# A graph attention kernel whose gathers set the pace: rows staged ahead, work in the first gather moved further behind its inputs, longer buffer rings

## The chip, the core and the metric

The kernel runs on one core of a Trainium2 chip. The metric is the device time of one execution in microseconds (us). The times shown are the median of three runs, and one profiled execution gives the trace. TensorE is PE in the rows (its weight load PEld), VectorE is DVE, ScalarE is ACT, GpSimd is POOL and SyncE is SP.

## What is computed

N = 6250 nodes with 256 features, E = 200000 edges sorted by destination. The core of the reference:

```python
def gat_layer(x, W, a_l, a_r, b, src, dst, num_nodes):
    z = (x @ W).reshape(num_nodes, heads, d)
    e = el[src] + er[dst]                       # el, er: z against a_l, a_r
    e = jnp.where(e > 0, e, NEG_SLOPE * e)
    m = jax.ops.segment_max(e, dst, num_segments=num_nodes)
    ex = jnp.exp(e - m[dst]); s = jax.ops.segment_sum(ex, dst, num_segments=num_nodes)
    out = jax.ops.segment_sum(z[src] * (ex / s[dst])[:, :, None], dst, num_segments=num_nodes)
    return out + b[None, :, :]
...
x = x + gat(relu(gat(xn))) + mix(xn)            # 2 heads, then 1; xn = layernorm(x)
x = x + ffn(layernorm(x))                       # 8 experts, all of them, weighted
```

`mix` is an attention by second-order features: per head of 32 channels it sums keys, products of key pairs and values over all nodes, then reads these sums with the features of each query.

## The kernel before, in words

The work runs in seven stages, one after another, each in a block that ends with a barrier over all engines.

1. `first_stage` (L151): the edges are loaded and put in steps of 128 edges, so that no step crosses a block of 128 destination nodes (1612 steps, run as 1616). POOL loads rows of edge numbers by indirect DMA (L264, L269); VectorE compares the rows of L269 with each node in five groups of ten to find the node's first edge (L440 to L446). POOL may refill one of the two group buffers only when VectorE has counted it (`s_u`). Meanwhile ScalarE, TensorE and SP run a loop over the 50 node tiles: normalise (L540), transpose (L478), copy (L545), project (L486), copy z (L552), store z in `ztab` (L314). The z copies go through two buffers, `zs`. SP first stores all of X in `xtab` (L308) and then serves the z stores.
2. `edge_softmax` "a" (L583): POOL writes `er` of each node to its first edge (L618, 50 indirect DMAs). In 101 units of 16 steps, VectorE makes a one-hot of the low source bits (L726), TensorE multiplies it by the table of scores (64 matmuls, L675 and L678), VectorE takes the maximum (L731). Then come scans over the edges and the exponentials.
3. `gather_and_sum` (L910): for each of 1616 steps POOL gathers 128 rows of `ztab` (L890) into one of 16 buffers `G`, ScalarE scales them (L978), TensorE multiplies them by a one-hot of destinations (L1024), VectorE adds the result to the block's sum in `acc` (L1117). VectorE makes the one-hots for eight steps at a time (L874). One round is 32 steps; with each of 49 rounds goes one node tile of the key sums of `mix`: its transposes, projections, norms, features (L157) and key sums (L1034, L1042).
4. `second_projection` (L1445): a loop over the 50 tiles like that of the first stage, with VectorE making the input (L1489, L1493) and copying the scores (L1497).
5. `edge_softmax` "b", one head, 6. `gather_and_mix` (L1210), the same 1616 steps on the second z, with the queries of `mix`, and 7. `experts`.

What sets the order: every engine's list of instructions is written by hand, and an engine takes its list in order. Semaphores are counts; `gated` is a wait with a count of its own. The gather has these rings: POOL may run up to 16 steps ahead of ScalarE and is let on eight steps at a time; ScalarE may run up to 16 steps ahead of TensorE, also by eights; TensorE runs up to three steps ahead of VectorE (`NB`, two in the second gather). Inside a round, work for the node tile is put behind step n by tests such as `if n == 9`. The head of POOL's list of a half ring:

```python
gated(pool, "pool", s_gs, t * RING + HALF * (n // HALF + 1))
pool.indirect_dma_start(G[n][:, :], None, ztab, bass.IndirectOffsetOnAxis(
    ap=idx[:, slot, first + n:first + n + 1], axis=0)).then_inc(s_row[n], 16)
```

and of the key sums on TensorE, which wait for the features that VectorE forms behind step 4h + 1:

```python
if n % 4 == 3:
    key_sums(i, n // 4)          # waits for s_kf, features of head n // 4
```

## Time and profile before

| | us |
|---|---|
| median of 3 runs | 6188.66 |
| lowest and highest | 6186.13, 6193.89 |
| the profiled execution | 6194.51 |
| its span in the profile | 6192.8 |

| engine | busy us | share of the span |
|---|---|---|
| TensorE | 5052.3 | 82% |
| VectorE | 3648.0 | 59% |
| GpSimd | 3294.8 | 53% |
| ScalarE | 2807.0 | 45% |

The profiled execution lies 5.85 us above the median, 1.7 us of it outside its span. The shares of busy time are means over stages that have different limits, so they say little by themselves: each stage has to be read alone, by windows of its own. "Idle before" in a group of the profile is the time that the engine stood still just ahead of those instructions, and the arrow names what ended it.

### The profile page before, as it was taken

To read this page: it belongs to the slowest core of one execution; us is meant where nothing else is said; L and a number is where in the kernel's file an instruction comes from. 1 tells how busy PE (TensorE), PEld (TensorE's weight loads), DVE (VectorE), ACT (ScalarE), POOL (GpSimd) and SP (SyncE) were. 2 spreads that over 40 slices of the span, in tenths; PEclk is the share of its full clock that TensorE was granted. 3 is DMA by queue.
4 is the path that set the end of the run, shared out by engine and by line. 5 is a ranking of instruction groups with operands and counts; after the bars stand their busy time and mean duration, and the time that the engine had idled before them with its cause. 6 is when DMAs were issued, how large, how long until landed. Compare 5 with 4: busy or idle time off the path is not lost. (4 is left out here: it accounts for less than half of the span.)

```text
span 6192.8 us, 139785 instructions
## 1 busy us (share of the span) xinstructions
PE 5052.3 (82%) x33189; PEld 3603.0 (58%) x33189; DVE 3648.0 (59%) x7430; ACT 2807.0 (45%) x6867; POOL 3294.8 (53%) x3539
## 2 busy tenths in 40 slices
PE   5794777777787777759588888888888879999999
PEld 3693444434444444338466666666566648888888
DVE  5788677676766767648766556665555644222222
ACT  4001555555555555520255555555555534444443
POOL 4401777777777777712377777777777740000000
PEclk8896999999999999989799999999999979999999
DMA  6651333333333333338333433333333350000000
GB/s 214 142 182 65 105 110 109 110 111 111 110 109 110 110 110 110 108 73 274 109 115 114 115 113 114 115 114 114 115 115 113 114 156 5 7 5 7 5 7 6
DMA packets 291871, 627.78 MB, mean 101 GB/s; under 512 B 80805, under 2 KB 159267, under 8 KB 291688
## 3 DMA queue, kind: packets, MB, share of 16 engines
q0 software_dynamic: 160832, 428.90, 24.3%
q1 hardware_dynamic: 116660, 195.13, 9.6%
q10 hardware_dynamic: 14328, 3.14, 0.7%
q8 instruction: 23, 0.38, 0.0%
q14 instruction: 28, 0.23, 0.0%
HBM read 582.03 MB, written 44.88 MB: 101 GB/s over the span
## 5 line engine op out<-in xcount | busy, mean ns | idle before, releaser
L890 POOL DMA_INDIRECT g_row<-ztab,g_idx x1616 | 1544.6, 956 | 487.3 <-issue 428.0
L890 POOL DMA_INDIRECT w_row<-ztab,w_idx x1616 | 1531.1, 947 | 486.5 <-issue 428.6
L1350 PE MATMUL w_ps<-w_scaled,w_onehot 128*128 128x257 f32 x3232 | 1128.2, 441 | 348.6 <-ACT w_scaled L1282 232.9
L978 ACT ACTIVATE g_scaled<-g_row,ex 128x128 f32<-128x128 f32 x3232 | 1086.4, 393 | 663.7 <-DMA g_row<-ztab,g_idx 634.3
L1282 ACT ACTIVATE w_scaled<-w_row,ex 128x256 f32<-128x256 f32 x1616 | 812.9, 508 | 861.0 <-DMA w_row<-ztab,w_idx 856.4
L1024 PE MATMUL g_ps<-g_scaled,g_onehot 128*128 128x258 f32 x3232 | 1012.9, 427 | 213.8 <-DVE acc L1117 100.4
L1426 DVE TENSOR_TENSOR acc<-acc,w_ps 128x257 f32 x1616 | 682.2, 422 | 762.9 <-PE w_ps L1350 678.4
L1024 PEld LDWEIGHTS g_ps<-g_scaled,g_onehot 128*128 128x128 f32 x3232 | 594.3, 203 | 779.4 <-ACT g_scaled L978 437.1
L1117 DVE TENSOR_TENSOR acc<-acc,g_ps 128x258 f32 x1616 | 683.7, 423 | 564.5 <-PE g_ps L1024 377.7
L1350 PEld LDWEIGHTS w_ps<-w_scaled,w_onehot 128*128 128x128 f32 x3232 | 531.3, 203 | 676.6 <-ACT w_scaled L1282 541.9
L1034 PE MATMUL g_pK<-g_KF,g_vpad 128*33 128x512 f32 (+2 forms) x800 | 458.1, 658 | 217.8 <-DVE g_KF L157 216.3
L1729 DVE SCALAR_TENSOR_TENSOR acc<-f_pY,f_wt,acc 128x256 f32 (+1 forms) x392 | 172.1, 480 | 787.1 <-PE f_pY L1880 786.7
L1805 ACT ACTIVATE f_h<-f_pH,f_add,f_mul 128x256 f32<-128x256 f32 (+1 forms) x800 | 404.7, 557 | 465.6 <-PE f_pH L1859 464.9
L1337 PEld LDWEIGHTS w_qY<-KVS,w_QT 128*128 128x128 f32 x3136 | 397.8, 191 | 25.3 <-ACT w_QT L1302 12.7
L1337 PE MATMUL w_qY<-KVS,w_QT 128*128 128x33 f32 x3136 | 385.4, 267 | 0.0
L1859 PE MATMUL f_pH<-f_h,f_w 128*128 128x256 f32 (+1 forms) x1600 | 375.2, 377 | 2.9 <-ACT f_h L1805 2.3
L1859 PE MATMUL f_pH<-f_xT,f_w 128*128 128x256 f32 (+1 forms) x1600 | 375.0, 378 | 0.9 <-issue 0.9
L1880 PE MATMUL f_pY<-f_wo,f_h 128*128 128x256 f32 x1568 | 373.8, 381 | 0.4 <-ACT f_h L1805 0.4
L1859 PEld LDWEIGHTS f_pH<-f_xT,f_w 128*128 128x128 f32 x1600 | 302.3, 191 | 42.0 <-issue 1.2
L1859 PEld LDWEIGHTS f_pH<-f_h,f_w 128*128 128x128 f32 x1600 | 296.0, 190 | 46.8 <-issue 9.4
L1880 PEld LDWEIGHTS f_pY<-f_wo,f_h 128*128 128x128 f32 x1568 | 293.4, 190 | 46.6 <-issue 9.0
L1323 PE MATMUL w_qT<-ident,w_QF 128*128 128x128 f32 x1764 | 285.7, 287 | 9.8 <-DVE w_QF L157 9.2
(432 smaller groups left out, 6389.7 us busy)
## 6 DMA issues: line engine op xcount, KB each, us to landing
l_loa<-src_lo_d SPq DMA_DIRECT2D x101, 512.0 KB
l_lob<-src_lo_d SPq DMA_DIRECT2D x101, 512.0 KB
g_row<-ztab,g_idx POOLq DMA_INDIRECT x1616
w_row<-ztab,w_idx POOLq DMA_INDIRECT x1616
xtab<-acc SPq DMA_DIRECT2D x1, 6400.0 KB, 22.4
ztab<-zs SPq DMA_DIRECT2D x50, 128.0 KB, 1.8
g_x<-xtab SPq DMA_DIRECT2D x50, 128.0 KB
ztab<-z_zs SPq DMA_DIRECT2D x50, 128.0 KB
```

Of the source, the lines that this page charges most:

```text
L890: pool.indirect_dma_start(G[n][:, :], None, ztab, bass.IndirectOffsetOnAxis(ap=idx[:, slot, first + n:first + n + 1], axis=0)).then_inc(s_ ...
L978: ins = act.activation(GS[:, m, h * w:h * w + w], G[m][:, h * w:h * w + w], ACT.Copy, scale=T["ex"][:, bass.ds(at + n, 1), h])
L1024: pe.matmul(ps[n % NB][:, :], OH[:, m, :], GS[:, m, :], start=True, stop=True).then_inc(s_mm, 1)
L1034: pe.matmul(pK[h % BANKS][0:rows, :], values, KF[:, h % KEPT * MAIN:(h % KEPT + 1) * MAIN], start=False, stop=False, skip_group_check=True ...
L1117: dve.tensor_tensor(to, to, ps[n % NB][:, :], ALU.add).then_inc(s_add, 1)
L1282: act.activation(GS[:, m, 0:C], G[m][:, :], ACT.Copy, scale=T["ex"][:, bass.ds(at + n, 1), 0]).then_inc(s_gs, 1)
L1337: mm = pe.matmul(flat[:, h * V1:(h + nh) * V1], QT[:, g % 3, c % 4, :], rhs, start=False, stop=c == CH - 1, skip_group_check=True)
L1350: pe.matmul(ps[n % NB][:, :], OH[:, m, :], GS[:, m, :], start=True, stop=True).then_inc(s_mm, 1)
L1426: dve.tensor_tensor(to, to, ps[n % NB][:, :], ALU.add).then_inc(s_add, 1)
L1805: ins = act.activation(h[:, e % 2, c, 0:tiles * P], p[e % 2][:, c, 0:tiles * P], ACT.Relu, bias=add[:, layer, k:k + 1], scale=mul[:, layer ...
L1859: mm = pe.matmul(p[e % 2][:, m, 0:tiles * P], w[:, e, c, m * P:m * P + P], h_of(c), start=c == 0, stop=c == 1)
L1880: mm = pe.matmul(pY[e % 2][:, u, :], h2[:, e % 2, c, u * P:u * P + P], wo[:, e, c, :], start=c == 0, stop=c == 1)
```

## The change

It has five parts.

- Staged steps. POOL, done with the writes of `er` in each softmax, gathers some steps' rows ahead into `acc`, whose contents are dead then, eight steps to a chunk in a ring of six chunks. ScalarE's queue stores each chunk to a new table in HBM (`rows_a`, `rows_b`). These are the steps 7 and 15 of every 16 in softmax "a" (202 steps) and step 15 of every 16 in "b" (101). In the gathers POOL leaves these steps out, and SP loads their rows with plain DMAs into the same `G` buffers, each when its buffer's last rows have been scaled.
- Places in the first gather. A head's key sum moves from behind step 4h + 3 to 4h + 5, the last head's into the next round; the side sums from 6 to 19; the transposes of a tile from 9 to 25 of the round before, their copy from 12 to 4; the projections from 14 and 17 to 6 and 11; the root from 23 to 30; VectorE's parts accordingly.
- The first stage. z goes through six buffers (two `zs` and four in `KVS`), the z stores stand ahead of the store of X, which is cut in five, and the loop is written out. VectorE counts group 0 ahead of its copies of the turned edges and group 1 behind the starts.
- The second projection. z goes through ten buffers, and the loop is written out.
- The loop of ScalarE's loads in the softmaxes is written out, with the chunk stores between units: chunk k behind unit 29 + 27k/8 in "a", 41 + 5k in "b".

```diff
+CHUNK = 8
+CHUNKS = 6
+AHEAD = {"a": ((7, 15), 29, 27), "b": ((15,), 41, 40)}
...
 first_stage, SP
-                sp.dma_start(xtab[0:NT * P, :].rearrange("(k p) c -> p k c", p=P), X[:, :, :]).then_inc(s_x0, 16)
-                with sp.Fori(0, PAIRS) as i:
-                    for u in range(2):
-                        sp.wait_ge(s_zc, i * 2 + (u + 3))
-                        sp.dma_start(ztab[bass.ds(i * (2 * P) + u * P, P), :], zs[:, u, :]).then_inc(s_zd[u], 16)
+                for j in range(NT):
+                    sp.wait_ge(s_zc, j + 1)
+                    sp.dma_start(ztab[j * P:(j + 1) * P, :], zs[j % ZS]).then_inc(s_zd[j % ZS], 16)
...
+                    if j in range(19, 19 + 6 * parts, 6):
...
 first_stage, VectorE
+                count(0, J[0])
                 for k in range(JS):
                     a, b = 2 * k, min(2 * k + 2, JT)
...
+                count(1, J[0])
+                ch.link(dve.tensor_tensor(T["ends"][:, :], dx[:, 2:2 + COLS], dx[:, 1:1 + COLS], ALU.not_equal))
...
 edge_softmax, POOL
+                    for k, chunk in enumerate(chunks):
+                        if k >= CHUNKS:
+                            pool.wait_ge(s_away[k % CHUNKS], k // CHUNKS * 16)
+                        for j, at in enumerate(chunk):
+                            pool.indirect_dma_start(acc[:, k % CHUNKS * CHUNK + j, 0:C], None, ztab, bass.IndirectOffsetOnAxis(
+                                ap=T["src_of"][:, at:at + 1], axis=0)).then_inc(s_ahead[k % CHUNKS], 16)
...
 edge_softmax, ScalarE's queue
+                    def store_rows(k):
+                        size, at = len(chunks[k]), k % CHUNKS * CHUNK
+                        act.wait_ge(s_ahead[k % CHUNKS], (k // CHUNKS * CHUNK + size) * 16)
+                        act.dma_start(D["rows" + L][k * CHUNK * P:(k * CHUNK + size) * P, :].rearrange("(j p) c -> p j c", p=P),
+                                      acc[:, at:at + size, 0:C]).then_inc(s_away[k % CHUNKS], 16)
...
+                    away = {begin + pace * k // 8: k for k in range(len(chunks))}
+                    for u in range(UNITS):
+                        load_far(u)
+                        if u in away:
+                            store_rows(away[u])
...
 gather_rows, POOL
+            if n not in AHEAD[L][0]:
+                pool.indirect_dma_start(G[n][:, :], None, ztab, bass.IndirectOffsetOnAxis(
...
+def load_rows(sp, gated, rows, G, s_gs, s_row, i, n, L):
...
+    gated(sp, "sp", s_gs, i * ROUND + (n + 1))
+    sp.dma_start(G[n % RING][:, :], rows[at, :]).then_inc(s_row[n % RING], 16)
...
 gather_and_sum, ScalarE
                         if n == 4:
...
-                        if n == 12:
-                            act.wait_ge(s_t, i + 2)
+                            act.wait_ge(s_t, i + 1)
                             gated(act, "act", s_q, i * 2 + 2)
                             act.copy(xT[:, :, :], pT[:, :, :]).then_inc(s_xt, 1)
-                        if n == 23:
+                        if n == 30:
                             act.wait_ge(s_n2, i + 1)
                             act.activation(rt[:, :], nrm[:, :, :].rearrange("p a h -> p (a h)"), ACT.Sqrt).then_inc(s_rt, 1)
...
 gather_and_sum, TensorE
-                    if n % 4 == 3:
-                        key_sums(i, n // 4)
-                    if n == 6:
-                        gated(pe, "pe", s_kf, i * 9 + 2)
+                    if n % 4 == 1 and n > 1:
+                        key_sums(i, n // 4 - 1)
+                    if n == 19:
+                        gated(pe, "pe", s_kf, i * 9 + 11)
...
 gather_and_sum, VectorE
-                    if n == 26:
+                    if n == 27:
                         dve.wait_ge(s_rt, i + 2)
...
 second_projection, ScalarE
+                    if j >= Z2:
+                        act.wait_ge(s_zd[j % Z2], j // Z2 * 16)
+                    act.copy(zs[:, j % Z2, :], pZ[j % 2][:, 0:C]).then_inc(s_zc, 1)
```

SP's list in the first stage, before, from the end of the small loads to the stores of X (`acc`) and z (`zs`):

```order
L301 DMA gat_bias<-in_L_gnn_b_dram 128x256
L303 DMA block_of_d<-e_bri 128x13
L305 DMA block_of<-block_of_d 1x1664
L308 DMA xtab<-acc 128x50x256
L309 DMA qtab<-acc 128x256
L310 UNCONDITIONAL_BRANCH
L310 ISA
L314 ISA
L314 DMA ztab<-zs 128x256
```

and now:

```order
L311 DMA gat_bias<-in_L_gnn_b_dram 128x256
L313 DMA block_of_d<-e_bri 128x13
L315 DMA block_of<-block_of_d 1x1664
L318 DMA ztab<-zs 128x256 x2
L318 DMA ztab<-KVS 128x256 x2
L321 DMA er<-same 128x1664
L318 DMA ztab<-KVS 128x256 x2
L318 DMA ztab<-zs 128x256 x2
L325 DMA er<-same 128x1664
L318 DMA ztab<-KVS 128x256 x4
```

The z stores have moved ahead of every store of X, and the zero-fills of `er`, which stood far ahead, are now between them.

POOL's list from the softmax "a" into the first gather, before:

```order
L618 DMA er<-elr,first_edge 212992x2 x50
L622 DMA l_inita<-terms,first_dst 128x4
L614 UNCONDITIONAL_BRANCH
L82 ISA
L961 UNCONDITIONAL_BRANCH
L881 COPY g_idx<-src_of 128x32
L896 UNCONDITIONAL_BRANCH
L896 ISA
L112 ISA
L890 DMA g_row<-ztab,g_idx 128x256 x8
```

and now:

```order
L639 DMA er<-elr,first_edge 212992x2 x50
L646 DMA acc<-ztab,src_of 128x256 x202
L649 DMA l_inita<-terms,first_dst 128x4
L635 UNCONDITIONAL_BRANCH
L93 ISA
L1021 UNCONDITIONAL_BRANCH
L916 COPY g_idx<-src_of 128x32
L932 UNCONDITIONAL_BRANCH
L932 ISA
L123 ISA
L926 DMA g_row<-ztab,g_idx 128x256 x7
```

202 gathers stand now behind the writes of `er` and ahead of the load of the scans' start (`l_inita`), and each half ring of eight steps issues seven.

TensorE's list in a round of the first gather, before, from its third step (`g_ps` is a step's product, `g_pK` a key sum):

```order
L1024 MATMUL g_ps<-g_scaled,g_onehot 128x258
L112 REGISTER_ALU
L1023 REGISTER_ALU
L1024 MATMUL g_ps<-g_scaled,g_onehot 128x258
L112 REGISTER_ALU
L112 ISA
L1034 MATMUL g_pK<-g_KF,g_vpad 33x512
L112 REGISTER_ALU
L1023 REGISTER_ALU
L1024 MATMUL g_ps<-g_scaled,g_onehot 128x258
```

and now, from its first step:

```order
L1086 MATMUL g_ps<-g_scaled,g_onehot 128x258
L123 REGISTER_ALU
L1085 REGISTER_ALU
L1086 MATMUL g_ps<-g_scaled,g_onehot 128x258
L123 ISA
L1111 MATMUL g_pK<-g_KF,g_vpad 99x512
L123 REGISTER_ALU
L1085 REGISTER_ALU
L1086 MATMUL g_ps<-g_scaled,g_onehot 128x258
L123 REGISTER_ALU
```

The last head's key sum of the tile before stands behind the second step, and this tile's first head, whose features VectorE forms behind that step, no longer follows the fourth step but the sixth.

## Rows read from the trace of the kernel before

**Rows 1.** Windows by stage: busy of PE, PEld, DVE, ACT, POOL; clock, DMA share, GB/s.
```profile
588.00:2648.00 2060.00, 1620.16 (x5344) 841.85 (x5344) 1446.61 (x3292) 1134.76 (x3381) 1557.05 (x1666) 0.94 0.38 109
3026.00:5063.00 2037.00, 1679.01 (x8916) 1232.18 (x8916) 1221.44 (x2465) 1087.06 (x2253) 1542.26 (x1667) 0.94 0.40 114
```

**Rows 2.** Groups by line: the gathers on POOL, busy, mean ns, idle by releaser.
```profile
L890 POOL DMA_INDIRECT g_row<-ztab,g_idx x1616 | 1544.6, 956 | 487.3 <-issue 428.0 <-ACT g_scaled L978 52.1 <-POOL g_idx L881 7.2
L890 POOL DMA_INDIRECT w_row<-ztab,w_idx x1616 | 1531.1, 947 | 486.5 <-issue 428.6 <-ACT w_scaled L1282 49.9 <-POOL w_idx L881 8.0
```

**Rows 3.** Waits (us in total, times, longest us): POOL's idle before each gather stage.
```profile
POOL g_idx L881 <- POOLq L83: 333.8, 1, 333.8
POOL w_idx L881 <- POOLq L83: 198.1, 1, 198.1
```

**Rows 4.** Timeline of VectorE: last scores and first scan of each softmax.
```profile
505.84 3.69 DVE L801 TENSOR_TENSOR_SCAN l_P10a<-same,l_inita,l_erca 128x1664 f32<-128x1664 f32 x1 [0.54 <-PEq L614]
...
2982.00 3.68 DVE L801 TENSOR_TENSOR_SCAN l_P10b<-same,l_initb,l_ercb 128x1664 f32<-128x1664 f32 x1 [0.53 <-PEq L614]
```

**Rows 5.** Windows, tile er alone: POOL's row writes beside the score units.
```profile
204.00:253.00 49.00, 37.99 (x35) 0.93 0.61 184
2780.00:2826.00 46.00, 35.95 (x34) 0.92 0.78 244
```

**Rows 6.** Groups by line: VectorE's one-hot of a score unit.
```profile
L726 DVE TENSOR_SCALAR l_picka<-l_loa,l_owna 128x2048 bf16<-128x2048 bf16 x101 | 75.5, 747 | 10.1 <-DMA l_loa<-src_lo_d 10.1
```

**Rows 7.** Windows: DMA in the score units and where it is fullest.
```profile
253.00:490.00 237.00, 236.83 (x5192) 233.91 (x5190) 201.53 (x163) 0.00 (x0) 0.65 (x1) 1.00 0.53 182
2806.00:2960.00 154.00, 141.98 (x5197) 137.15 (x5192) 134.81 (x164) 0.00 (x0) 17.56 (x16) 1.00 0.82 280
20.00:25.00 5.00, 1.59 (x45) 1.60 (x46) 4.86 (x5) 0.00 (x0) 0.00 (x0) 1.00 1.09 351
35.00:40.00 5.00, 0.00 (x0) 0.00 (x0) 4.33 (x12) 0.00 (x0) 0.00 (x0) 1.00 1.01 423
```

**Rows 8.** Waits of PE and ACT on VectorE inside the first gather.
```profile
PE g_pK L1034 <- DVE g_KF L157: 216.3, 262, 2.3
ACT g_rt L996 <- DVE g_nrm L1156: 133.2, 44, 7.4
```

**Rows 9.** Timeline of VectorE, last 48 steps of the first gather.
```profile
2605.14 0.42 DVE L1117 TENSOR_TENSOR acc<-acc,g_ps 128x258 f32 x1
...
2646.66 0.42 DVE L1117 TENSOR_TENSOR acc<-acc,g_ps 128x258 f32 x1 [0.33 <-DVE acc L1117]
```

**Rows 10.** DMA issues: SP's load of one 128-row tile.
```profile
w_x<-xtab SPq DMA_DIRECT2D x49, 128.0 KB, 2.4
```

**Rows 11.** Timeline of the first stage: SP, ACT, POOL and VectorE.
```profile
53.21 16.67 SPq L309 DMA_DIRECT2D qtab<-acc  x1
76.31 0.37 ACT L552 COPY zs<-p_Z 128x256 f32<-128x256 f32 x1 [26.85 <-DMA ztab<-zs]
...
84.80 0.25 ACT L522 ACTIVATE root<-rs 128x40 f32<-128x40 f32 x1
...
107.34 0.60 DVE L425 CAST src_of<-e_pp 128x256 int32<-128x256 f32 x1 [17.20 <-PE e_pp L503]
...
126.99 2.13 POOL L269 DMA_INDIRECT ex<-dst_f,row_tile  x1 [25.10 <-DVEq L446]
...
142.58 1.49 DVE L444 TENSOR_TENSOR ends<-ex,node 128x1280 f32<-128x1280 f32 x1 [9.71 <-DMA ex<-dst_f,row_tile]
...
163.68 0.37 ACT L580 COPY wproj<-p_w 128x256 f32<-128x256 f32 x1 [0.78 <-PE p_w L514]
...
180.34 1.89 DVE L456 TENSOR_REDUCE chain<-ends 128x1 f32<-128x1664 f32 x1
```

**Rows 12.** Timeline of VectorE in the second projection, one pair of tiles.
```profile
2700.51 0.61 DVE L1489 SCALAR_TENSOR_TENSOR z_xs<-acc,small,gat_bias 128x128 f32<-128x128 f32 x2 [0.70 <-issue]
...
2704.34 0.61 DVE L1489 SCALAR_TENSOR_TENSOR z_xs<-acc,small,gat_bias 128x128 f32<-128x128 f32 x2 [0.70 <-issue]
```

More of the change, by code:

```diff
@@ L37 @@
 UNITS = (STEPS + UA - 1) // UA
+ZS = 6
 SLOTS = 4
@@ L489, in pairs @@
                 def pairs(first, last_):
-                    with pe.Fori(first, last_) as i:
-                        for u in range(2):
-                            turn(i * 2 + (u + 1), 1 - u)
-                            project(i * 2 + u, u)
+                    for j in range(2 * first, 2 * last_):
+                        turn(j + 1, (j + 1) % 2)
+                        project(j, j % 2)
                 turn(0, 0)
@@ L569, in _ @@
+                normalised(0)
+                normalised(1)
+                transposed(0)
+                def pairs(first, last_):
+                    for j in range(2 * first, 2 * last_):
+                        transposed(j + 1)
+                        normalised(j + 2)
+                        z_out(j)
+                pairs(0, K // 2 - 1)
                 roots(2, K, NT)
@@ L610, in edge_softmax @@
             s_ones, = S("l_ones")
+            s_ahead, s_away = [S(*[f"l_{name}{n}" for n in range(CHUNKS)]) for name in ("ahead", "away")]
+            steps = staged_steps(L)
+            chunks = [steps[k:k + CHUNK] for k in range(0, len(steps), CHUNK)]
+            _, begin, pace = AHEAD[L]
             s_lo, s_far = [S(*[f"{name}{n}" for n in range(SLOTS)]) for name in ("l_lo", "l_far")]
```

345 lines of the change are left out of this document (185 added, 160 removed).

## The prediction

> **What bounds the kernel now.** I read the windows by stage first [rows 1], because the stages run one after another and each has its own limit. The two gathers take 2060 and 2037 us of 6192.8. In the first TensorE is busy 79%, VectorE 70%, ScalarE 55%, and POOL 76%; that alone does not name the bound. The groups by line do [rows 2]: a gather keeps POOL 956 ns, and of its 487.3 us of idleness 428.0 are "issue", a gap in which nothing is waited for, and only 52.1 a wait for ScalarE. Busy time, issue and that wait come to (1544.6 + 428.0 + 52.1) / 1616 = 1.253 us for each gather, 2025 of the stage's 2060 us. So POOL's own list is the pace. In the second gather it is (1531.1 + 428.6 + 49.9) / 1616 = 1.244 us. In the softmaxes the opposite holds: POOL stands idle for 333.8 and 198.1 us ahead of its gather stages [rows 3], while TensorE is busy throughout the score units [rows 7]. In the first stage the last row that ends the stage is VectorE's reduction at 180.34, behind a counting that POOL fed late [rows 11]. Everything behind 5063 us (the experts) isn't touched.
>
> **The change part by part.** All sums are against the profiled execution's 6194.5 us.
>
> *First gather.* POOL issues 28 instead of 32 gathers a round. In 49 rounds these are 196 gathers x 1.253 = 245.6 us less. The 6 staged steps of the last 48 give almost nothing: VectorE, kept by its last work on the key sums, takes those 48 steps from 2605.14 to 2647.08 at its own pace, 0.87 us a step [rows 9], not at POOL's; I count 1 us. Then the next limit. A round will be 28 x 1.253 + 0.4 (index copies) = 35.5 us. VectorE's round costs at the least 32 x 0.87 = 28 us for the steps with their one-hots, and of its other work (busy 1446.6 x 40.6 / 2060 = 28.5 us a round, less 19.1 for the adds and the one-hots, so 9.4) about 5 us fit in the gaps of 0.33 us that it leaves between two adds [rows 9]. That is 32.5 us of 35.5: it fits, with little slack. TensorE's waits for features, 216.3 us, and ScalarE's for the norms, 133.2 us [rows 8], were hidden under POOL's pace and are worth nothing alone, but they would no longer fit; moving the key sums four steps back removes the first. One new wait appears: VectorE wants the root behind step 27, and ScalarE takes it behind step 30, which at POOL's pace is 3.3 us later. If VectorE already lags three steps, that costs nothing, and while it is behind TensorE can still run three products ahead. For these tight places I add 0.4 us a round, 20 us; nothing is the lower end, 1.5 us a round the upper (a rival below). SP's loads of the 4 staged steps are 128 KB like the one that lands in 2.4 us [rows 10], and each is let go 16 steps, some 18 us, before its use: hidden, and if that cover went, each load would show 2.4 us. First gather: -245.6 - 1 + 20 = **-227 us**.
>
> *Second gather.* 101 x 1.244 = 125.6 us less; its VectorE is busy 1221.4 of 2037 us, so I add only 6 for waits: **-120 us**.
>
> *First softmax.* POOL is free at about 588 - 334 = 254 [rows 1, 3], the scores end at 505.8 [rows 4]. 202 gathers x 1.253 would end at 507. But beside the units POOL is slower: its 35 writes of `er` take 37.99 / 35 = 1.085 us there [rows 5], 1.39 with the gap of 0.30 us [rows 2]. A staged gather then costs between 1.25 and 1.39 us; I take 1.35, nearer to the row of the same stretch. It ends at 254 + 273 = 527, with the load of the scans' start and the last store at 530: 24 us late; by the ends of the range 4 to 33. The other view is the DMA [rows 7]: the scores load 182 GB/s at a share of 0.53; the gathers 0.36 of 1616 in 2060 us, 0.46 us of full share each; the stores, 128 KB at the fullest row of such pieces (351 GB/s at 1.09), 0.41 us each. From 254 that is 133 + 93 + 83 = 309 us, at 1.08 together 286 us where 251 stood: 35 us late; by bytes (98.7 MB at 385 GB/s, between 351 and 423) 5 us. I take **+25 us**. ScalarE's queue holds the loads of far rows behind each chunk store. A unit takes (505.8 - 204) / 101 = 3.0 us; the first store stands 15 us behind its chunk, 8 gathers of 1.35 us against 3.4 units make the margin shrink by about 1 us a chunk, and from chunk 15 or so the units go at POOL's pace: no cost beyond POOL's end, which is counted.
>
> *Second softmax.* Here POOL has time: 101 x 1.33 from 3026 - 198 = 2828 ends at 2962, the scores at 2982 [rows 1, 3, 4]. The DMA has less: 280 GB/s at a share of 0.82 already [rows 7]. 0.82 x 154 + 101 x (0.46 + 0.41) = 214 us of share, at 1.08 198 us where 154 stood: 44 us late; by bytes at 423 GB/s 10. I take **+25 us**.
>
> The Trainium skill has a rule that speaks against staging here: "SBUF — State Buffer", in the box on the "DVE blocks DMA" trap, says that while VectorE runs an instruction in a two-port mode, POOL is locked out of the shared port and can't write its descriptors. Were that so for every one-hot, it would be a rival (the third below). The trace agrees in part only: POOL's writes cost 1.085 us, not twice as much.
>
> *First stage.* ScalarE stands 26.85 us for a z store, which SP could issue only after X's stores had let it go (16.67 us) [rows 11]. That goes, but little comes of it: ScalarE stops for the second set of roots, 84.80 [rows 11], after its eighth tile in any case. What counts is POOL's wait of 25.10 us for the first count [rows 11]. The count (four instructions, 6.1 us) now fits in VectorE's wait of 17.20 us before 107.34, so POOL fills group 2 from 102 instead of 126.99. Groups 3 and 4 then follow the counts 1 and 2 at about 124 and 137, group 4 lands 15.6 us later, as group 2 did before (126.99 to 142.58) [rows 11], and with its count the end is near 160 instead of 182.2; "ends" has been formed on the way. ScalarE's own tail ended at 164 [rows 11] and gets 3 to 8 us shorter by the same wait. **-22 us** (-12 to -28). The cover of the z stores is the ring of six: 42 tiles and 8 copies in 79 us [rows 11] are over 1.5 us a tile, 9 us for six, and a fifth of X is 1.3 MB, 4 us at 351 GB/s.
>
> *Second projection.* A pair of tiles takes 2704.34 - 2700.51 = 3.83 us, of it 0.70 us "issue" at the loop's end [rows 12], and 0.20 in the middle. Written out, most of these 0.9 us x 24 = 22 us go, and other waits of the pair show a little: **-20 us** (-10 to -28). The ten buffers alone are worth nothing, as no wait for a store stands in that loop.
>
> Sum: -227 - 120 + 25 + 25 - 22 - 20 = -339, so 6194.5 - 339 = 5855.5 for a profiled execution. The one of before lies 5.85 us over the median of its runs; taking that off gives **5850 us**.
>
> **The rivals.**
>
> *VectorE becomes the bound of the first gather.* For it: 32.5 of 35.5 us, and the root three steps late. Against it: rings of 3 and 16 steps. If the root's wait and its backlog cost 1.9 us a round instead of 0.4, that is 49 x 1.5 = 74 us more: 5924. Chance 0.17.
>
> *The staging is hidden wholly.* Units and gathers share the DMA without delay, POOL keeps 1.25 us: +4 and 0 instead of +25 and +25: 5804. For it: the share of 0.53 in the first. Against it: 0.82 in the second. Chance 0.08.
>
> *One-hots lock POOL out.* Each unit of 3.0 us, 2.0 in the second ((2982 - 2780) / 101), holds a one-hot of 0.747 us [rows 6]. If POOL stood for all of it, a staged gather would cost 1.253 / (1 - 0.25) = 1.67 us, and 1.244 / (1 - 0.37) = 1.97 in the second. The scores' blocks would end at 254 + 337 + 3 = 594 and 2828 + 199 + 3 = 3030: +88 and +48 instead of the 50: 5936. Against it: the row of 1.085 us. Chance 0.10. This is what the skill's rule named above would make of it.
>
> *The change doesn't do what it says:* fewer gathers on POOL give no time, as something else holds 1.25 us a step. Then the gathers stay and the rest gives -22 - 20 + 50 = +8: about 6197. Against it: "issue", a gap without a wait, is nine tenths of POOL's idleness between gathers [rows 2]. Chance 0.03.
>
> *Slower: staged rows come late.* SP takes its list in order; if a load waited for its turn behind the tile's other DMAs until its step was due, ScalarE would stand at each of the 303 staged steps for the 2.4 us of a landing [rows 10], 727 us: 6194.5 - 339 + 727, about 6577. From 339 / 303 = 1.1 us a step on, the change is slower than before. Against it: nothing that SP waits for comes later than the step that frees the buffer. Chance 0.03.
>
> **How the numbers follow.** My forecast has 0.59, the rivals 0.17, 0.08, 0.10, 0.03 and 0.03. The forecast with the ends of its terms reaches from some 5790 to 5920; with VectorE's rival and the lock the high side goes to 5950, and below I take 5775, a little under the hidden staging. Outside lie the last two rivals, and the tails of the others, together under 2 in 10. A measurement of this kernel can tell 0.2%, 12 us, from no change. Faster by more: 0.94; within: the fourth rival, 0.03; slower: the fifth, 0.03.
>
> **What would show it.** Right: the first gather near 1833 us with POOL's 1414 gathers still at 1.25 us and waits for ScalarE under 100 us; the second near 1917; the scores' ends some 25 us later in their stages, with POOL's staged gathers at 1.3 to 1.4 us; the first stage at 160; the second projection's pair at 3.0 us. Wrong: POOL's wait for ScalarE in the first gather over 100 us with VectorE busy over 85% (the first rival), ScalarE's wait for rows loaded by SP (the last), staged gathers at 1.7 us (the lock).

## The result, and the profile after

The changed kernel takes 6161.71 us, the median of 5 runs (6160.47 to 6164.35), against 6193.08 us of the kernel before, also of 5 (6186.13 to 6194.0). The ratio is 0.9956, with a 95% interval of 0.9944 to 0.9968. It is faster by 0.4%, some 30 us, where 339 us were forecast. The profiled execution has a span of 6162.4 us.

Each stage is counted here from its first instruction to the first of the next. The sums of the prediction's terms stand beside what came.

| stage | before | after | difference | forecast |
|---|---|---|---|---|
| first stage | 187.8 | 166.3 | -21.5 | -22 |
| softmax "a" | 399.7 | 441.4 | +41.7 | +25 |
| first gather | 2060.6 | 2091.6 | +31.0 | -227 |
| second projection | 114.5 | 91.1 | -23.4 | -20 |
| softmax "b" | 263.7 | 328.5 | +64.8 | +25 |
| second gather | 2037.3 | 1916.4 | -120.9 | -120 |
| experts | 1129.2 | 1127.1 | -2.1 | 0 |

Three terms hold within 4 us. The two softmaxes took 57 us more than forecast, and the first gather alone missed by 258 us. One profiled execution gives these lengths, and they scatter: among the kernels below, the last score of softmax "a" comes 348.0 to 359.2 us after the stage's start in eight whose code is the same there, that of "b" 279.6 to 288.0 in eight. In the first gather four such kernels lie within 3 us of each other (1924.6 to 1927.5). The windows by stage, of the two gathers (columns as in [rows 1]: busy time of PE, PEld, DVE, ACT and POOL, then granted clock, DMA share, GB/s):

```profile
608.00:2699.00 2091.00, 1737.37 (x5348) 905.39 (x5348) 1446.95 (x3292) 1011.51 (x3382) 1353.91 (x1464) 0.87 0.37 108
3119.00:5035.00 1916.00, 1581.32 (x8916) 1233.49 (x8916) 1222.79 (x2465) 1024.34 (x2253) 1446.04 (x1566) 0.97 0.42 121
```

Against [rows 1], POOL has 202 instructions and 203 us of work less in the first gather, as the change says, and the stage is longer all the same. The same 5348 matrix instructions kept TensorE busy 1737.4 us where they had taken 1620.2, at a granted clock of 0.87 instead of 0.94. In the second gather the clock is 0.97. The gathers' groups of the page, as in [rows 2]:

```profile
L926 POOL DMA_INDIRECT g_row<-ztab,g_idx x1414 | 1343.0, 950 | 723.0 <-issue 416.7
L926 POOL DMA_INDIRECT w_row<-ztab,w_idx x1515 | 1435.0, 947 | 461.1 <-issue 422.7
```

The second group looks as it did: POOL's list is still the pace. In the first, 723.0 us of idleness hold only 416.7 of "issue". The waits inside the first gather say where the rest is, and who waits for whom (us in total, times, longest us). Before:

```profile
PE g_ps L1024 <- DVE acc L1117: 100.4, 157, 3.5
...
ACT g_scaled L978 <- DMA g_row<-ztab,g_idx: 634.3, 1148, 2.7
```

and now:

```profile
PE g_ps L1086 <- DVE acc L1195: 229.5, 304, 3.5
PE g_ps L1086 <- ACT g_scaled L1038: 91.8, 158, 9.6
...
ACT g_scaled L1038 <- PE g_ps L1086: 1059.8, 200, 24.0
ACT g_scaled L1038 <- DMA g_row<-ztab,g_idx: 8.9, 13, 1.6
...
POOL g_row L926 <- issue: 416.7, 1313, 18.9
POOL g_row L926 <- ACT g_scaled L1038: 305.0, 99, 3.9
```

The chain is to be read backwards: POOL waits 305 us for ScalarE, ScalarE 1059.8 for TensorE (before, it waited 634.3 us for rows that POOL gathered, and 133.2 for VectorE's norms [rows 8]), and TensorE for VectorE's adds. ScalarE hardly waits for a row any more, and not once for one that SP loads. So the staged rows come in time, and the bound has moved from POOL to TensorE and VectorE. TensorE's wait for the features [rows 8] is gone, but its wait for `acc` has grown from 100.4 us to 229.5.

Where does TensorE wait? One place of each round, in the timeline of the changed kernel:

```profile
1015.59 1.02 PE L1096 MATMUL g_pK<-g_KF,g_vpad 128*66 128x512 f32 x2
1016.14 0.42 DVE L1195 TENSOR_TENSOR acc<-acc,g_ps 128x258 f32 x1 [0.77 <-PE g_ps L1086]
1016.48 0.68 DVE L1232 TENSOR_REDUCE g_nrm<-g_sqk 128x16 f32<-128x512 f32 x1
...
1016.84 0.70 PE L1086 MATMUL g_ps<-g_scaled,g_onehot 128*128 128x258 f32 x2 [0.23 <-DVE acc L1195]
1017.19 0.17 DVE L1233 TENSOR_TENSOR g_nrm<-g_nrm,sq 128x16 f32<-128x16 f32 x1
1017.40 0.18 DVE L1234 TENSOR_SCALAR g_nrm<-g_nrm 128x16 f32<-128x16 f32 x1
1017.51 1.23 DVE L909 TENSOR_TENSOR g_onehot<-g_numbers,dst_of 128x1024 f32<-128x1024 f32 x1
...
1018.73 0.98 DVE L1195 TENSOR_TENSOR acc<-acc,g_ps 128x258 f32 x2
...
1019.46 0.85 PE L1086 MATMUL g_ps<-g_scaled,g_onehot 128*128 128x258 f32 x2 [1.92 <-DVE acc L1195]
```

Behind its add of step 15 VectorE has the sums of the squares (the change put them there), and directly after them the one-hots of half a ring, which stand at every eighth step. Its next add comes 2.6 us later. TensorE has made product 18 and may not run more than three ahead, so it stops for 1.92 us. What follows is in windows of one microsecond (columns as above):

```profile
1017.00:1018.00 1.00, 0.54 (x2) 0.14 (x2) 0.93 (x4) 1.00 (x5) 0.70 (x2) 1.00 0.44 127
1018.00:1019.00 1.00, 0.00 (x0) 0.00 (x0) 1.00 (x3) 1.00 (x5) 0.79 (x1) 1.00 0.40 131
1019.00:1020.00 1.00, 0.54 (x2) 0.41 (x3) 0.86 (x3) 0.53 (x2) 0.91 (x1) 0.93 0.44 107
1020.00:1021.00 1.00, 1.00 (x7) 0.69 (x6) 0.68 (x2) 0.00 (x0) 0.70 (x2) 0.50 0.36 66
...
1026.00:1027.00 1.00, 1.00 (x4) 0.45 (x3) 0.63 (x2) 0.00 (x0) 0.69 (x2) 0.65 0.23 90
1027.00:1028.00 1.00, 1.00 (x6) 0.68 (x4) 0.42 (x1) 0.00 (x0) 0.70 (x2) 1.00 0.43 131
```

The granted clock falls from 1.00 (2.4 GHz) to 0.50 (1.2 GHz) as TensorE starts again, and comes back after 6.7 us, in which TensorE is busy without a gap. In 80 us from 1000 on there are three such dips in two rounds, some 20 us. A dip costs at the most some 3.3 us, half of its length: an estimate from the two levels, for work that TensorE has to do in any case.

The smaller part of the miss is in the softmaxes, in "b" above all. The units' windows, and a stop of VectorE that returns four times (at 2911.57, 2945.13, 2976.48 and 3008.16, of 12.91, 12.30, 11.09 and 10.39 us; one is shown):

```profile
2790.00:3075.00 285.00, 190.10 (x6468) 182.57 (x6469) 174.00 (x226) 0.46 (x1) 158.25 (x150) 0.85 0.92 285
```

```profile
2911.57 0.99 DVE L766 TENSOR_REDUCE l_valb<-l_b0b 128x800 f32 x1 [12.91 <-PE l_b0b L713]
```

and the wait of TensorE that stands behind them, in the waits of that stage:

```profile
PE l_b0b L710 <- DMA l_farb<-far: 75.9, 8, 29.2
...
DVE l_pickb L761 <- DMA l_lob<-src_lo_d: 25.8, 22, 15.4
```

Of the 75.9 us, 29.2 are one wait at the start of the stage; the other 46.7 lie in the main in the four stops. `l_farb` are the rows of 4 KB, two for each unit, that ScalarE's queue loads, the queue that has the 13 chunk stores too, 12 of them of 1 MB. In softmax "a" VectorE never waits longer than 8.1 us for TensorE's scores, and TensorE's waits for these rows come to 21.2 us, 5.0 at most. There the DMA is full, at a share of 0.99 against 0.54 before:

```profile
300.00:400.00 100.00, 88.37 (x1838) 87.04 (x1836) 72.08 (x58) 0.00 (x0) 77.28 (x75) 0.95 0.99 355
```

POOL's staged gathers are done at 1.34 us each in it (202 from 230.6 to 500.6), so it isn't POOL that ends this stage.

### The profile page after: what moved, and what is told of

Same layout as the page of the kernel before. It is cut to its first block and busy times, and to the rows that moved or that the text cites. A ratio compares the mean times of both kernels' runs of the same rounds, so it can differ in the third digit from the quotient of the medians.

```text
span 6162.4 us, 138630 instructions
## 1 busy us (share of the span) xinstructions
PE 5084.0 (83%) x33193; PEld 3680.7 (60%) x33193; DVE 3650.4 (59%) x7430; ACT 2620.9 (43%) x6868; POOL 3316.5 (54%) x3539
## 5 line engine op out<-in xcount | busy, mean ns | idle before, releaser
L926 POOL DMA_INDIRECT g_row<-ztab,g_idx x1414 | 1343.0, 950 | 723.0 <-issue 416.7
L926 POOL DMA_INDIRECT w_row<-ztab,w_idx x1515 | 1435.0, 947 | 461.1 <-issue 422.7
L1038 ACT ACTIVATE g_scaled<-g_row,ex 128x128 f32<-128x128 f32 x3232 | 981.7, 388 | 1068.7 <-PE g_ps L1086 1059.8
L1086 PE MATMUL g_ps<-g_scaled,g_onehot 128*128 128x258 f32 x3232 | 1097.8, 451 | 340.4 <-DVE acc L1195 229.5
L1439 PE MATMUL w_ps<-w_scaled,w_onehot 128*128 128x257 f32 x3232 | 1051.0, 423 | 324.5 <-DVE acc L1515 190.7
L1371 ACT ACTIVATE w_scaled<-w_row,ex 128x256 f32<-128x256 f32 x1616 | 744.4, 504 | 238.5 <-DMA w_row<-ztab,w_idx 231.6
L1391 ACT COPY w_QT<-w_qT 128x512 f32<-128x512 f32 x441 | 257.2, 583 | 442.9 <-PE w_qT L1412 440.4
L1096 PE MATMUL g_pK<-g_KF,g_vpad 128*66 128x512 f32 (+2 forms) x700 | 390.2, 642 | 3.4 <-DVEq L1205 2.9
L646 POOL DMA_INDIRECT acc<-ztab,src_of x303 | 316.4, 1044 | 110.5 <-issue 91.7
```

Of the source, the lines that this page charges most:

```text
L1038: ins = act.activation(GS[:, m, h * w:h * w + w], G[m][:, h * w:h * w + w], ACT.Copy, scale=T["ex"][:, bass.ds(at + n, 1), h])
L1086: pe.matmul(ps[n % NB][:, :], OH[:, m, :], GS[:, m, :], start=True, stop=True).then_inc(s_mm, 1)
L1096: pe.matmul(pK[h % BANKS][0:rows, :], values, KF[:, h % KEPT * MAIN:(h % KEPT + 1) * MAIN], start=False, stop=False, skip_group_check=True ...
L1371: act.activation(GS[:, m, 0:C], G[m][:, :], ACT.Copy, scale=T["ex"][:, bass.ds(at + n, 1), 0]).then_inc(s_gs, 1)
L1439: pe.matmul(ps[n % NB][:, :], OH[:, m, :], GS[:, m, :], start=True, stop=True).then_inc(s_mm, 1)
```

## The experiments

The first theory after the result: the first gather's round is set by TensorE and VectorE, and by the clock that TensorE loses behind its stops, while POOL is not the limit. Rivals: the new places cost what the staging gives; the staged loads hold the round up; VectorE's work sets the round in whatever order. All kernels start from the changed one. Lengths of the first gather are from the first index copy to the second projection's first load. The ratios are to runs of the kernel before made together with each kernel; their medians reach from 6182.66 to 6193.08, so a difference between two medians of the table can be some 10 us off, and the ratios are the safer measure.

| kernel | median us | ratio to before (95%) | first gather |
|---|---|---|---|
| before | 6193.08 | 1 | 2060.6 |
| changed | 6161.71 | 0.9956 (0.9944-0.9968) | 2091.6 |
| old_places | 6112.18 | 0.9883 (0.9867-0.9900) | 2051.6 |
| no_stage | 6174.35 | 0.9977 (0.9968-0.9987) | 2076.9 |
| stage_b | 6119.58 | 0.9886 (0.9870-0.9903) | 2086.5 |
| spread | 5990.54 | 0.9684 (0.9668-0.9700) | 1924.6 |
| spread_b_only | 6102.69 | 0.9868 (0.9851-0.9884) | 2067.8 |
| filler | 6027.55 | 0.9748 (0.9732-0.9764) | 1966.7 |
| norms_only | 5989.35 | 0.9681 (0.9665-0.9697) | 1926.4 |
| no_stage_filler | 6134.35 | 0.9912 (0.9895-0.9928) | 2052.0 |
| spread_filler | 5994.48 | 0.9688 (0.9672-0.9705) | 1928.5 |
| spread_small | 5974.64 | 0.9660 (0.9644-0.9676) | 1925.8 |
| spread_pool | 5986.06 | 0.9681 (0.9665-0.9697) | 1927.5 |
| mix_queues | 5973.12 | 0.9649 (0.9633-0.9665) | 1926.0 |
| best | 5976.72 | 0.9657 (0.9641-0.9673) | 1926.8 |
| best_one_a | 5973.57 | 0.9652 (0.9636-0.9668) | 1948.1 |

### The order and the staging, one without the other

old_places takes the function of the first gather from the kernel before and keeps the loads of staged rows in SP's list:

```diff
-                    if n % 4 == 1 and n > 1:
-                        key_sums(i, n // 4 - 1)
+                    if n % 4 == 3:
+                        key_sums(i, n // 4)
...
```

> Theory (TensorE and VectorE set the round of the first gather, POOL no longer does): the changed kernel with the first gather's order of before, its 202 steps still staged. TensorE waited 216 + 100 us for VectorE in that order already; with POOL's pace of 40.6 us a round gone, the round falls to some 39 to 41.5 us, the stage to 1990 to 2090, the total to 6060 to 6160. Rival (the new places are what takes the gain): the stage falls to POOL's 1833 to 1870 us, total 5910 to 5950. Rival (loading staged rows holds the round up): stage as in the changed kernel, near 2090, and ScalarE's waits for rows loaded by SP over 100 us.

Staging with the order of before makes the first gather 9 us shorter than with nothing staged: 2051.6 against 2060.6. The rival that the new places alone take the gain falls: 1833 to 1870 was nowhere near. POOL's 202 gathers less are worth next to nothing in either order.

no_stage stages nothing, stage_b only the steps of the second softmax:

```diff
-AHEAD = {"a": ((7, 15), 29, 27), "b": ((15,), 41, 40)}
+AHEAD = {"a": ((), 29, 27), "b": ((), 41, 40)}
```

> The changed kernel with no step staged in either softmax. Theory (TensorE and VectorE set the first gather's round): the first gather stays within 2060 to 2100 us, as POOL's 1616 gathers at 1.25 us take 2025; softmaxes back by 41 and 63 us, the second gather 121 us longer: 6162 - 41 - 63 + 121 = 6179, between 6150 and 6190. Rival (the loads of staged rows hold up the first gather): it falls from 2091 to 2060, total 6148.

```diff
-AHEAD = {"a": ((7, 15), 29, 27), "b": ((15,), 41, 40)}
+AHEAD = {"a": ((), 29, 27), "b": ((15,), 41, 40)}
```

> The changed kernel with the 101 steps of the second softmax staged alone. Theory: the first softmax gives back 41 us, the first gather stays at 2060 to 2100 us, the second keeps 1916: total near 6121 (6090 to 6130). Rival (staging does help the first gather, and the new places cost it): the first gather rises by up to 227 us, total up to 6350.

Both came as the theory said, 6174 and 6120. Without a staged row the first gather in its new order still takes 2077 and 2087 us, 16 and 26 more than before, so the loads of staged rows don't hold it up. The second gather is back at 2040.8 in no_stage, and it is 1917.4 in stage_b: there a staged step is worth 1.22 us.

### The place of VectorE's pile

spread moves four pieces of VectorE's work on the norms, the sums of squares among them to where TensorE is busy with its 16 side sums anyway:

```diff
-                    if n == 14:
+                    if n == 18:
                         gated(dve, "dve", s_qv, i * 2 + 4)
...
-                    if n == 15:
+                    if n == 19:
                         ch.link(dve.tensor_reduce(flat, sqk[:, :].rearrange("p (g d) -> p g d", d=DM), AX_X, ALU.add))
...
-                    if n == 27:
+                    if n == 22:
                         dve.wait_ge(s_rt, i + 2)
...
-                    if n == 28:
+                    if n == 23:
```

> The changed kernel, VectorE's work on the norms moved: squares from behind step 14 to 18, their sums from 15 to 19 (beside TensorE's side sums), the reciprocal from 27 to 22, the query from 28 to 23. Theory (the round is lost where VectorE's work piles up between its adds ahead of steps 16 and 0: TensorE stops 1.9 us at step 17 and 1.3 us at step 1 of each round, and then runs some 6.7 us at a granted clock of 0.50): both stops get shorter, the round falls from 41.3 to 38 to 40 us, total 6000 to 6100. Rival (the sum of TensorE's and VectorE's work sets the round, wherever it stands): within 15 us of 6162.

5990.5 us, a little below the 6000 to 6100 expected, and the first gather is 167 us shorter. The round takes 37.5 us on the mean where it took 41.0. The same work on every engine, in another order:

```profile
603.00:2527.00 1924.00, 1572.19 (x5348) 803.01 (x5348) 1445.22 (x3292) 1021.42 (x3382) 1355.35 (x1465) 0.97 0.41 117
```

```profile
PE g_ps L1086 <- DVE acc L1195: 217.1, 410, 3.5
```

The sum of TensorE's waits for VectorE has hardly changed, 217.1 us against 229.5, but it is made of 410 waits instead of 304. What has gone is busy time: 1737.4 to 1572.2, which is 165 of the 167 us, with the clock at 0.97. Long waits became short ones, and the clock fell less.

norms_only leaves the last two moves out, so that these lines stand as in the changed kernel (against spread):

```diff
-                    if n == 22:
+                    if n == 27:
                         dve.wait_ge(s_rt, i + 2)
...
-                    if n == 23:
+                    if n == 28:
```

> The changed kernel with only the squares (14 to 18) and their sums (15 to 19) moved, the reciprocal and the query left at 27 and 28. Theory (the one stop of 1.9 us between the products of steps 18 and 19, and the clock behind it, took most of the gain): at least three quarters of what all four moves gave, 6162 - 130 to 171 = 5990 to 6032. Rival (the pile ahead of step 0 matters as much): 6060 to 6090.

5989.4: the first two moves are the whole gain. Its windows warn against taking the mean clock for the bound:

```profile
603.00:2527.00 1924.00, 1628.01 (x5348) 841.14 (x5348) 1445.15 (x3292) 1020.04 (x3381) 1356.46 (x1464) 0.93 0.41 117
```

With a clock of 0.93 and 56 us more of busy time the stage is as long as with 0.97. So busy time can't be added up to the length either, and that 165 of spread's 167 us are busy time is no proof of the cause; the next experiment is. Why the dips that norms_only keeps cost nothing isn't shown.

### Useless work in the stop

The order may shorten the round by itself, and the clock follow it. filler tells the two apart: it keeps the changed kernel's places and gives TensorE more to do, two products that nothing reads, between product 18 and the stop.

```diff
                         tile_sums(i, n, 2)
+                        if n == 18:
+                            gated(pe, "pe", s_qv, i * 2 + 4)
+                            for _ in range(2):
+                                pe.matmul(pQ[:, :], ident[:, :], wqkv[:, 0, 0:512], start=True, stop=True)
```

> The changed kernel with its own places; TensorE makes two products of 128x512 that nothing reads (some 1.9 us, into the bank that is free then) behind its product of step 18, where it stopped 1.9 us in the changed kernel. Theory (what the stop costs is the granted clock of 0.50 for 6.7 us behind it, not the stop): the dip behind step 18 goes, some 3 us a round come back, the first gather falls from 2091 to 1930 to 2000 us, total 6000 to 6070. Rival (VectorE's pile of work itself sets the round, the clock only fills TensorE's slack): no gain, or up to 30 us slower by the filler's own time, total 6160 to 6190.

6027.6 us: 98 products more, 196 instructions, and the kernel is 134 us faster. The timeline of TensorE shows it:

```profile
1022.78 0.70 PE L1086 MATMUL g_ps<-g_scaled,g_onehot 128*128 128x258 f32 x2 [0.23 <-DVE acc L1199]
1023.31 1.88 PE L1142 MATMUL g_pQ<-wqkv,ident 128*128 128x512 f32 x4
...
1025.37 0.70 PE L1086 MATMUL g_ps<-g_scaled,g_onehot 128*128 128x258 f32 x2 [0.17 <-issue]
1025.90 1.98 PE L1104 MATMUL g_pQ<-g_KF,g_vpad 128*66 128x64 f32 x16
```

and the windows of one microsecond behind it (TensorE's busy time, clock, DMA share, GB/s):

```profile
1025.00:1026.00 1.00, 0.83 (x5) 1.00 0.39 127
1026.00:1027.00 1.00, 1.00 (x11) 1.00 0.31 53
1027.00:1028.00 1.00, 1.00 (x9) 1.00 0.66 215
```

Product 19 starts no earlier behind product 18 than it did (2.59 us, before 2.62), so the stop itself has cost the same. But the 16 side sums behind it take 1.98 us; in the changed kernel they took 3.08. VectorE's list is the same to the instruction. The mean clock of the stage is 0.95 instead of 0.87. This shows that the clock behind the stop, not the stop, was the larger part of the loss: 125 us of this stage, 2.5 a round, where spread gains 167. (By the ratios the whole kernel gains 129 us.) The clock still falls behind the stop at step 1, which has no filler.

no_stage_filler, the same edit with nothing staged, asks whether the loss was there, hidden, while POOL set the pace:

```diff
-AHEAD = {"a": ((7, 15), 29, 27), "b": ((15,), 41, 40)}
+AHEAD = {"a": ((), 29, 27), "b": ((), 41, 40)}
...
+                        if n == 18:
+                            gated(pe, "pe", s_qv, i * 2 + 4)
...
```

> The changed kernel with no step staged, and the two unread products behind step 18. Theory (with 32 gathers a round POOL needs 40.5 us, so a clock kept up is hidden but for what lies above POOL's pace): the first gather falls from 2077 to 2050 to 2070 us, total 7 to 27 us under the 6174 of the version with no step staged. Rival (the clock's loss is worth 3 us a round whatever POOL does): the first gather falls to 1950, total 6045.

The first gather falls from 2076.9 to 2052.0 us and no further: 25 us, against 125 with the rows staged. The median is 40 us under no_stage's, beyond the 7 to 27 expected, but the profiled spans differ by 22 (6158.7 and 6136.6), and no_stage's own runs reach from 6160.65 to 6177.11. So it is 25 to 40 us, a third of the gain with staged rows at the most. In the other direction, spread_b_only takes the staged rows of the first gather away from spread:

```diff
-AHEAD = {"a": ((7, 15), 29, 27), "b": ((15,), 41, 40)}
+AHEAD = {"a": ((), 29, 27), "b": ((15,), 41, 40)}
```

> The version with spread VectorE work, with no step staged in the first softmax. Theory (once the round is mended POOL's pace is the limit again, so staging in the first softmax is worth something only now): POOL's 1616 gathers bring the first gather from 1924 to 2035 to 2060 us, the first softmax gives back 37 us: total near 5990 + 120 - 37 = 6073 (6060 to 6090). Rival (staging in the first gather is worth nothing in any order, as in the changed kernel): the first gather stays near 1924, total 5953.

The first gather takes 2067.8 us, 8 above the range for POOL's pace. (The total, 6102.7, is 13 us above its range; the scores of "b" ended 8 us later than in spread.) So the two parts are worth something only together. Nothing staged: 2060.6 in the old order, 2076.9 in the new, 2067.8 spread. Staged: 2051.6, 2091.6, 1924.6.

spread_filler puts one unread product ahead of the stop of 0.85 us that is left at step 1:

```diff
+                        if n == 0:
+                            gated(pe, "pe", s_xt, i + 1)
+                            pe.matmul(pQ[:, :], ident[:, :], wqkv[:, 0, 0:512], start=True, stop=True)
```

> The version with spread VectorE work; TensorE makes one product of 128x512 that nothing reads (0.94 us) behind its product of step 0, ahead of its stop of 0.85 us there. Theory (the granted clock of 0.50 behind that stop is what is left of the clock's cost: mean 0.97 over the first gather): the mean clock rises to 0.99 or 1.00, the first gather falls from 1924 to 1880 to 1905 us, total 5945 to 5972. Rival (the rest of the round, 37.7 us against POOL's 35.5, is VectorE's and TensorE's alternating waits, not the clock): within 8 us of 5990.

The rival holds: 1928.5, no gain, with the clock at 0.98. So the clock behind that stop is not what keeps the round at 37.5 us instead of POOL's 35.5. TensorE and VectorE still wait for each other in turns, 224.0 and 192.6 us; that these waits set the round is likely, and not shown: which of their pieces would have to move next was not tried.

### Where the chunk stores stand

```diff
-CHUNK = 8
-CHUNKS = 6
+CHUNK = 4
+CHUNKS = 12
...
-                    away = {begin + pace * k // 8: k for k in range(len(chunks))}
+                    away = {begin + pace * k // 16: k for k in range(len(chunks))}
```

> The version with spread VectorE work, the staged chunks cut from 8 steps (1 MB a store) to 4 (twelve chunk buffers instead of six). Theory (in the second softmax TensorE waits four times 10 to 13 us for loads of far rows, 46 us, which stand behind a 1 MB store in ScalarE's queue): halved stores halve the stops, the second softmax gives back 15 to 25 us, the first, whose DMA share is 0.98, under 5: total 5965 to 5975. Rival (DMA bandwidth alone makes both softmaxes longer): within 5 us of 5990.

spread_small has chunks of four steps. The scores of softmax "b" end 6.7 us earlier (272.9 against 279.6 us after the stage's start), those of "a" 1.5 later. The stops behind the stores have become shorter: the longest of VectorE is 7.7 us where it was 11.8 in spread. TensorE's waits for `far` rows read 61.0 us against 46.0, but 26.1 of them are one wait at the start of the stage, which in spread's list stands under another name; behind it 34.9 us are left. So halved stores make the stops shorter and don't take them away, and the stage gains less than the 15 to 25 us expected. The median, 5974.6, lies in the theory's range, 16 us under spread's, but the intervals of the two ratios overlap and the profiled spans differ by only 3.7 us.

spread_pool issues the stores from POOL's queue, each behind the gathers of the next chunk:

```diff
+                        if k:
+                            store_rows(k - 1)
+                    store_rows(len(chunks) - 1)
...
-                        if u in away:
-                            store_rows(away[u])
```

> The version with spread VectorE work, the chunk stores issued by POOL's queue, each behind the next chunk's gathers, so that ScalarE's queue holds the far rows' loads alone. Theory (the loads wait behind the stores in one queue): the four stops of 10 to 13 us in the second softmax go, it gives back 30 to 45 us, the first under 10: total 5945 to 5960. Rival (DMA bandwidth alone): within 5 us of 5990.

In softmax "b" the scores end after 259.7 us instead of 279.6, and TensorE has no wait for `far` left. The waits of that stage now begin with

```profile
DVE l_pickb L759 <- DMA l_lob<-src_lo_d: 71.2, 61, 10.8
```

with the DMA share at 0.96. The wait of 10.8 us stands at the start of the stage; behind it VectorE waits 59 times, 1.5 us at most. So of the 68 us that the scores of "b" lost between no_stage (211.3) and spread, 20 are the queue. The other 48 go with a full DMA; that they are bandwidth is read from the share and from these waits, no run changes it alone. In "a" the move costs 14 us (369.3 against 355.0). POOL's list is longer by 26 issues there: its last staged gather starts at 521.9 instead of 500.5 and its last store at 526.7, near the end of the scores at 535. The total, 5986, missed the expected 5945 to 5960 on both counts: the queue's part was smaller, and "a" lost. The Trainium skill, "DMA: Bandwidth & Descriptors", section "Queues, rings and completion order", says that SP and ScalarE each own one ring on every one of the same DMA engines, and that these take packets from the rings in turn. By it a small load waits behind the bytes of its own ring, while another ring's bytes share with it. The stops of 10 to 13 us behind 1 MB stores, their shorter kind behind 0.5 MB, and their absence once the stores are in another ring, agree. Why only four of the 13 stores brought such a stop isn't shown.

mix_queues therefore has POOL store in "b" alone:

```diff
+                        if L == "b" and k:
+                            store_rows(pool, k - 1)
...
-                        if u in away:
+                        if L == "a" and u in away:
```

> The version with spread VectorE work; the chunk stores issued by POOL in the second softmax alone, by ScalarE's queue in the first. Theory (each stage keeps what it had apart from the other): the first softmax's scores end after 355 us, the second's after 260, total 5970 (5962 to 5978). Rival (the gain in the second depends on how the first ended): 5980 to 5995.

5973.1, as expected, with the scores of "a" after 356.8 us and those of "b" after 266.3, 6 later than expected. In the four kernels whose stores in "b" are POOL's they end after 259.7 to 266.3 us, against 279.6 to 288.0 in the eight with 1 MB stores in ScalarE's queue: the queue is worth some 20 us. best is mix_queues with the edit of spread_filler:

> Both of these edits together. Theory: they lie in different stages and add: 5990 - 20 - (what spread_filler gains, 18 to 45) = 5925 to 5952. Rival (filler is worth nothing): 5970.

5976.7: the filler is worth nothing, here as in spread_filler. best_one_a stages one step of 16 in "a" instead of two:

```diff
-AHEAD = {"a": ((7, 15), 29, 27), "b": ((15,), 41, 40)}
+AHEAD = {"a": ((15,), 29, 27), "b": ((15,), 41, 40)}
```

> The version with both edits, one step of 16 staged in the first softmax instead of two (101 instead of 202). Theory (the round of the first gather is the larger of POOL's list and what TensorE and VectorE need): POOL's round is 30 x 1.253 + 0.4 = 38.0 us, the first gather rises to 1935 to 1945, the first softmax's scores end some 20 us earlier: total 10 to 30 us above the version with two. Rival (the DMA's bandwidth in the first softmax costs more than the steps bring): 5 to 20 us below it.

5973.6, level with the two, so neither forecast held. The first gather is 21.3 us longer (1948.1) and the scores of "a" end 24.5 us earlier (328.8 against 353.3). Here what the second staged step brings the gather and what it costs the softmax cancel. mix_queues, best and best_one_a lie within their intervals of each other; each is 3.4 to 3.5% faster than the kernel before, and about 3% faster than the changed one.

## Why the prediction was wrong

- *The first gather, -227 forecast, +31 measured.* POOL's part was counted rightly: POOL has 202 gathers less, and where POOL stayed the pace, in the second gather, the stage is 120.9 us shorter for 120 forecast. The step that failed is the next limit: "That is 32.5 us of 35.5: it fits, with little slack", with 0.4 us a round for tight places. Three things in it were wrong. The waits of 216.3 and 133.2 us [rows 8] were called hidden and their removal by the new places taken for granted; the first moved to the adds. The sum was made for VectorE alone, with some 5 us of its other work put into gaps of 0.33 us; the pieces are of 0.68 us and more, they stand in piles, and three products of lead are less than a pile of 2.6 us. And TensorE's clock stood in no term, though [rows 1] had it at 0.94 and [rows 7] at 1.00 in the score units. It went to 0.87, 117 us more of busy time for the same work. Of the 258 us missed, the order and the clock account for 167 (spread); the other 91, from 1833 to 1924.6 us, stay without a shown cause.
- *VectorE's rival*, 74 us for a round with waits, named the place and the direction; the round was 41.0 us long against 35.5, 5.5 us more where it said 1.9. It left out that a stop costs a second time through the clock.
- *"The change doesn't do what it says"* had a chance of 0.03 and its reason against it was the 428 us of "issue" [rows 2]. For the first gather that is what happened: POOL was the pace at 40.6 us a round, and something else stood right behind it, at 40.6 in the old order and 41.4 in the new (stage by 50.5 rounds). "Issue" tells that POOL is the bound now, not how far off the next one is.
- *Softmax "a"*, +25 forecast, +41.7 measured. Both views were worked out, 35 us by shares and 5 by bytes, and a value between them taken. The share was nearer: at 0.99 the DMA is full, at 355 GB/s, and the other kernels with the same code in this stage took 430.2 to 439.0 us, 31 to 39 more than before. (The 0.36 that the gathers got in that sum stands in no row; with the 0.38 of [rows 1] it gives 39 us.) POOL's price of 1.35 us was 1.34.
- *Softmax "b"*, +25 forecast, +64.8 measured. Against the stage with nothing staged (255.6 us, 8.1 shorter than before) it is +72.9. From no_stage to spread, 48 us went with the full DMA, where the share's view had said 44, and 20 with ScalarE's queue. The prediction had ScalarE's loads behind each store in "a" only, and there as a wait for POOL's rows, not as bytes in one ring.
- *One-hots lock POOL out*: refuted. A staged gather in softmax "a" cost 1.34 us, not 1.67. POOL's 303 staged gathers took 1044 ns each on the page, and their median in softmax "a" is 946 ns; the gathers of the first gather stage take 950 on the mean. Of the rule that the Trainium skill has in "SBUF — State Buffer", in the box on the "DVE blocks DMA" trap, the trace could show these 94 ns at the most; whether the one-hots run in such a mode no run shows.
- *Slower, rows come late*: refuted, ScalarE never waited for a row that SP loads.
- *First stage*: -21.5 for -22. POOL fills the third group (`ex`) from 102.15, as forecast (102), and the fourth (`r_g`) from 120.35, where some 124 was forecast; the last count's chain ends at 160.69.

```profile
102.15 0.94 POOL L283 DMA_INDIRECT ex<-dst_f,row_tile  x1 [0.30 <-issue]
...
120.35 2.89 POOL L283 DMA_INDIRECT r_g<-dst_f,row_tile  x1 [4.08 <-DVEq L445]
```

- *Second projection*: -23.4 for -20. Between the first rows of two pairs lie 2.82 us instead of the 3.83 of [rows 12]:

```profile
2740.31 0.60 DVE L1581 SCALAR_TENSOR_TENSOR z_xs<-acc,small,gat_bias 128x128 f32<-128x128 f32 x2
...
2743.13 0.60 DVE L1581 SCALAR_TENSOR_TENSOR z_xs<-acc,small,gat_bias 128x128 f32<-128x128 f32 x2
```

## What to carry to other kernels

Before work is taken from the engine that sets the pace, work out the next bound for every other engine with its piles, not with its busy time spread evenly: here the limit behind POOL's 40.6 us a round was some 41, not 35.5. Look at where a short ring's producer stops and at the granted clock of the microseconds behind it; moving two pieces of VectorE's work four steps on was worth 170 us, five times the whole change. And transfers that are hidden by time are not hidden by bandwidth or by queue: here the count by shares of the DMA came nearer than the one by bytes, and small loads that were due waited behind large stores in their queue.

## What the hardware showed that was not expected

- A stop of TensorE of 1.92 us was followed by 6.7 us at a granted clock of 0.50. Unread products in the stop kept the clock at 1.00 and made the kernel 134 us faster. The Trainium skill, "TensorE: Matmul & The Clock Gate", section "HAM oscillation — how this bites in real kernels", describes a kernel in which every wait between two bursts of matmuls brings the clock down to its lower level, so that the cost is paid anew each time. The trace agrees in that: the dip behind this stop comes again in the next round. But the page's waits are longer; here a stop of 1.92 us was enough.
- A lower mean clock can cost nothing: with 0.93 and with 0.97 over the stage the first gather took 1926.4 and 1924.6 us.
- Four times in softmax "b" the scores stopped 10 to 13 us for a 4 KB load in the queue of the 1 MB stores; with stores of half the size for 7.7 us at the most, and with the stores in another queue, never.
